# Two cross-attention stages on TensorE: all four row groups of the first scores in one burst

## The diff under test

All 16 heads of the first scores of a sequence are computed in one burst that goes round the four 32-row groups: groups 0 and 1 into the two banks of `s_bank`, groups 2 and 3 into the first two of the banks of the lowered scores (`q_low`). VectorE takes the maxima of `q_low` first and of `s_bank` second. The burst waits until the first two exponentials of the sequence two before are done, and the lowered scores wait for the maximum that frees `q_low`. `qk` and `qm` get a third buffer, `vm` a fourth in the second stage; the order of pieces in a slot is new on every engine. The prologue of each cross-attention starts one slot earlier, the outputs of the second come one slot later, and the experts begin one slot later. Not shown: the placement of the `prob` buffers in the second stage, the waits on the counts that follow from the new buffers, and the order of GpSimd's pieces.

```diff
@@ -203,23 +212,29 @@
         xT = [sb(f"xT{u}", [P, 2, P]) for u in range(2)]
         qk = [sb(f"qk{u}", [P, 2, P]) for u in range(2)]
         qm = [sb(f"qm{u}", [P, 4, P]) for u in range(2)]
-        vm = [sb(f"vm{u}", [P, 4, 4 * 40]) for u in range(3)]
...
         if first:
             turned = [sb(f"turned{u}", [P, 2, 2 * P]) for u in range(2)]
+        qk.append(sb("qk2", [P, 2, P]))
+        qm.append(sb("qm2", [P, 4, P]))
 
 
         if first:
             s_bank = ps("s_bank", [P, 1024])
-            q_bank = [ps(f"q_bank{k}", [P, 512]) for k in range(4)]
+            q_low = ps("q_low", [P, 1024])
+            q_high = [ps(f"q_bank{k}", [P, 512]) for k in (2, 3)]
             y_bank, x_bank = ps("y_bank", [P, 512]), ps("x_bank", [P, 512])
         else:
-            q_bank = [ps(f"q_bank{k}", [P, 512]) for k in range(2)]
+            q_low = ps("q_low", [P, 1024])
             x_bank, y_bank = ps("x_bank", [P, 512]), ps("y_bank", [P, 512])
-            q_bank += [ps(f"q_bank{k}", [P, 512]) for k in (2, 3)]
+            q_high = [ps(f"q_bank{k}", [P, 512]) for k in (2, 3)]
             s_bank = ps("s_bank", [P, 1024])
+        q_bank = [q_low[:, 0:512], q_low[:, 512:1024], q_high[0][:, :], q_high[1][:, :]]
+        first_scores = [s_bank[:, 0:512], s_bank[:, 512:1024], q_bank[0], q_bank[1]]
 
         def wait(eng, name, q, per_seq=1, k=1):
...
@@ -297,16 +312,17 @@
                                   ALU.mult).then_inc(s["ab_ready"], 1)
 
             def row_max(q, half):
-                wait(dve, "scores_ready", q, 2, half + 1)
-                dve.tensor_reduce(negmax[q % 2][:, 8 * half:8 * half + 8],
-                                  s_bank[:, :].rearrange("p (h k) -> p h k", h=8), AX.X, ALU.max,
-                                  negate=True).then_inc(s["max_ready"], 1)
+
+                wait(dve, "scores_ready", q)
+                at, bank = (8, q_low) if half == 0 else (0, s_bank)
+                dve.tensor_reduce(negmax[q % 2][:, at:at + 8], bank[:, :].rearrange("p (h k) -> p h k", h=8), AX.X,
+                                  ALU.max, negate=True).then_inc(s["max_ready"], 1)
 
...
@@ -355,36 +371,35 @@
                 if i == 0:
                     set_up()
                 if first:
+                    if within(i - 2, NSEQ):
+                        row_max(i - 2, 0)
+                        row_max(i - 2, 1)
+                        shifts(i - 2)
                     if within(i - 4, NSEQ):
                         divide(i - 4)
-                    if within(i + 4, NSEQ):
-                        moments(i + 4)
                     if within(i - 5, NSEQ):
                         add_gated(i - 5)
                         z_moments(i - 5)
+                    if within(i + 5, NSEQ):
+                        moments(i + 5)
+                    if within(i - 4, NSEQ):
+                        take_output(i - 4)
+                    if within(i, NSEQ):
+                        rotate(i)
+                else:
                     if within(i - 2, NSEQ):
                         row_max(i - 2, 0)
-                    if within(i - 1, NSEQ):
-                        rotate(i - 1)
-                    if within(i - 4, NSEQ):
-                        take_output(i - 4)
+                    if within(i - 5, NSEQ):
+                        take_output(i - 5)
                     if within(i - 2, NSEQ):
                         row_max(i - 2, 1)
                         shifts(i - 2)
-                else:
+                    if within(i + 5, NSEQ):
+                        moments(i + 5)
+                    if within(i - 5, NSEQ):
+                        z_moments(i - 5)
                     if within(i - 4, NSEQ):
                         divide(i - 4)
-                    if within(i + 4, NSEQ):
-                        moments(i + 4)
-                    if within(i - 2, NSEQ):
-                        row_max(i - 2, 0)
-                    if within(i - 4, NSEQ):
-                        take_output(i - 4)
-                    if within(i - 2, NSEQ):
-                        row_max(i - 2, 1)
-                        shifts(i - 2)
-                    if within(i - 4, NSEQ):
-                        z_moments(i - 4)
 
             return slot
...
@@ -596,43 +613,44 @@
 
             def slot(i):
                 if first:
-                    if within(i - 3, NSEQ):
-                        take_shiftT(i - 3)
                     if within(i, NSEQ):
-                        normal_inputs(i)
-                    if within(i - 2, NSEQ):
-                        take_v(i - 2)
+                        take_xT(i)
+                    if within(i - 1, NSEQ):
+                        take_v(i - 1)
                     if within(i - 10, NSEQ):
                         normal_output(i - 10)
+                    if within(i + 1, NSEQ):
+                        normal_inputs(i + 1)
+                    if within(i - 2, NSEQ):
+                        take_shiftT(i - 2)
+                    if within(i - 3, NSEQ):
+                        exponential(i - 3, 0)
+                    if within(i - 4, NSEQ):
+                        take_gate(i - 4)
+                    if within(i - 3, NSEQ):
+                        exponential(i - 3, 1)
+                        exponential(i - 3, 2)
+                        exponential(i - 3, 3)
+                else:
+                    if within(i - 1, NSEQ):
+                        take_qk(i - 1)
+                        take_v(i - 1)
                     if within(i - 3, NSEQ):
                         exponential(i - 3, 0)
                         exponential(i - 3, 1)
+                    if within(i - 2, NSEQ):
+                        take_shiftT(i - 2)
+                    if within(i - 12, NSEQ + 1):
+                        take_output(i - 12)
+                    if within(i - 3, NSEQ):
                         exponential(i - 3, 2)
-                    if within(i - 4, NSEQ):
-                        take_gate(i - 4)
-                    if within(i - 3, NSEQ):
                         exponential(i - 3, 3)
                     if within(i, NSEQ):
                         take_xT(i)
-                else:
-                    if within(i - 3, NSEQ):
-                        exponential(i - 3, 0)
-                        exponential(i - 3, 1)
-                        exponential(i - 3, 2)
-                        exponential(i - 3, 3)
-                    if within(i - 1, NSEQ):
-                        take_qk(i - 1)
-                        take_v(i - 1)
-                    if within(i, NSEQ):
-                        normal_inputs(i)
-                    if within(i - 10, NSEQ):
-                        normal_output(i - 10)
-                    if within(i - 2, NSEQ):
-                        take_shiftT(i - 2)
-                    if within(i - 11, NSEQ + 1):
-                        take_output(i - 11)
-                    if within(i, NSEQ):
-                        take_xT(i)
+                    if within(i + 1, NSEQ):
+                        normal_inputs(i + 1)
+                    if within(i - 11, NSEQ):
+                        normal_output(i - 11)
 
             return slot
...
@@ -701,37 +719,38 @@
                 pe.matmul(x_bank[:, at:at + P], xT[q % 2][:, 1, :], w[:, 2 * P:3 * P], start=True,
                           stop=True).then_inc(s["v_psum"], 1)
 
-            def scores(q, half):
-                u = q % 2
+            def scores(q):
+                u = q % 3
                 if q == 0:
                     pe.wait_ge(s["setup_step"], 6 * part + 1)
                     if not first:
                         pe.wait_ge(g["swapped"], 64)
-                if half == 0:
-                    wait(pe, "q_ready", q)
-
-                    wait(pe, "shiftT_ready" if first else "shift_ready", q - 1)
-                else:
-                    wait(pe, "max_ready", q, 2, 1)
-                if not first:
-
-                    for b in range(2):
+
+                wait(pe, "shiftT_ready" if first else "shift_ready", q - 1)
+                for b in range(4):
+                    if b == 2:
+
+                        wait(pe, "exp_done", q - 2, 4, 2)
+                        if q == 0 and not first:
+                            glu_wait(pe, "gated_ready", 3, 3)
+                    if not first:
+
                         for i in range(2):
                             src, dst = half_of(i), half_of((i + b) % 2)
-                            pe.matmul(s_bank[dst, 512 * b:512 * b + 512], identb[src, src],
-                                      heads(g["neg_mask"][b][src, q, :]), start=True, stop=False, skip_group_check=True)
+                            pe.matmul(first_scores[b][dst, :], identb[src, src], heads(g["neg_mask"][b % 2][src, q, :]),
+                                      start=True, stop=False, skip_group_check=True)
+                wait(pe, "q_ready", q)
                 for v in range(4):
```

(152 more changed lines are left out.)

11 lines of the change are left out of this document (5 added, 6 removed).

## What the kernel has to compute

```python
x = x + _L0_xattn_ref(_layernorm(x, axis=-1), ctx_1024, ...)   # norms, RoPE, scores + bias, gate
x = x + _L0_ffn_ref(_layernorm(x, axis=-1), ...)
x = x + _L1_xattn_ref(_layernorm(x, axis=-1), ctx_1024, ctx_1024, mask, ...)
x = x + _L1_ffn_ref(_layernorm(x, axis=-1), ...)

# core of both cross-attentions: 16 heads of 8 columns
scores = jnp.einsum('bhqd,bhkd->bhqk', Q, K) / math.sqrt(8)
scores = scores + _temporal_bias(L_q, L_kv)            # first one
scores = jnp.where(mask == 0, jnp.float32(-1e9), scores)  # second one
attn = jax.nn.softmax(scores, axis=-1)
out = jnp.einsum('bhqk,bhkd->bhqd', attn, V)
```

## Baseline

| | |
|---|---|
| time, median of 3 runs | 1519.18 us |
| the profiled execution's own time | 1514.84 us |
| its span in the trace | 1513.1 us |
| PE busy | 1416.5 us (94%) |
| PE weight loads (PEld) busy | 1018.5 us (67%) |
| DVE (VectorE) busy | 1058.1 us (70%) |
| ACT (ScalarE) busy | 941.8 us (62%) |
| POOL (GpSimd) busy | 687.7 us (45%) |
| PE share of the chain that ended last | 30% |
| first scores (line 727), 2048 matmul instructions | 152.2 us busy |
| maxima (line 301), 128 instructions | 156.4 us busy, 1222 ns each; 103.2 us idle before them, 101.7 of it ended by line 727 |
| exponentials (line 571), 256 instructions | 135.4 us busy, 600 ns each; 87.5 us idle before them, ended by line 782 |

### Profiler output for the unedited kernel

The page is one execution under the profiler, slowest core; times in us unless marked ns, Lnnn a source line. Parts: engine busy times, 40 slices in busy tenths (PEclk is TensorE's granted clock), DMA queues, the critical chain, the costliest instruction groups (busy, mean ns, idle before and its releaser), DMA issues. The chain is left out here.

```text
span 1513.1 us, 42222 instructions
## 1 busy us (share of the span) xinstructions
PE 1416.5 (94%) x16630; PEld 1018.5 (67%) x16630; DVE 1058.1 (70%) x2489; ACT 941.8 (62%) x2498; POOL 687.7 (45%) x840
## 2 busy tenths in 40 slices
PE   3999999969999999797999999979899999999999
PEld 2777777746777776564677777656577777766776
DVE  3677777768888887574888888857456566565665
ACT  1455555459898897334889898833365666655433
POOL 3345544459888887114788888712201111000000
PEclk9999999999999999899999999989799999999999
DMA  8100000000000000000000000020200000000000
GB/s 240 49 3 3 3 3 3 3 1 1 5 5 6 6 6 5 4 1 1 1 5 5 6 6 6 5 59 1 57 2 3 2 2 3 3 2 9 15 15 21
DMA packets 36260, 21.88 MB, mean 14 GB/s; under 512 B 13101, under 2 KB 35042, under 8 KB 35810
## 3 DMA queue, kind: packets, MB, share of 16 engines
q1 hardware_dynamic: 36066, 19.19, 4.9%
HBM read 12.91 MB, written 2.10 MB: 10 GB/s over the span
## 5 line engine op out<-in xcount | busy, mean ns | idle before, releaser
L1145 ACT ACTIVATE w_prob_l<-w_score_bank_l,w_bias_l,w_inv_norm_l 128x128 f32<-128x128 f32 x512 | 226.0, 470 | 5.6 <-DVE w_bias_l L1007 5.6
L301 DVE TENSOR_REDUCE n_negmax<-n_s_bank 128x8 f32<-128x1024 f32 x128 | 156.4, 1222 | 103.2 <-PE n_s_bank L727 101.7
L1074 POOL TENSOR_TENSOR w_half_turn_l<-w_raw_l,w_rot_s_l 128x256 f32<-128x256 f32 x256 | 204.8, 830 | 38.0 <-ACT w_raw_l L1117 38.0
L1091 POOL TENSOR_TENSOR w_inv_norm_l<-w_clipped_l,minus_half 128x16 f32<-128x16 f32 x64 | 204.7, 3199 | 5.7 <-ACT w_prob_l L1145 0.6
L571 ACT ACTIVATE n_prob<-n_q_bank 128x512 f32<-128x512 f32 x256 | 135.4, 600 | 87.5 <-PE n_q_bank L782 87.5
L727 PE MATMUL n_s_bank<-n_qk,n_qm 32*128 32x128 f32 x2048 | 152.2, 288 | 0.9 <-DVE n_negmax L301 0.9
L727 PEld LDWEIGHTS n_s_bank<-n_qk,n_qm 32*128 32x128 f32 x2048 | 129.0, 192 | 26.7 <-issue 15.6
L1003 DVE TENSOR_REDUCE w_negmax_l<-w_score_bank_l 128x8 f32<-128x1024 f32 x64 | 78.4, 1225 | 81.4 <-PE w_score_bank_l L1240 81.4
L1197 PE MATMUL w_qk_bank_l<-w_qkv,w_hT_l 128*128 128x512 f32 x256 | 122.9, 603 | 9.2 <-DVE w_rot_l L982 7.1
L1145 ACT ACTIVATION_READ_ACCUMULATOR w_prob_l<-w_score_bank_l,w_bias_l,w_inv_norm_l 128x1 f32 x512 | 112.2, 219 | 0.0
L1668 DVE SCALAR_TENSOR_TENSOR x_all<-x_y,x_weight,x_all 128x128 f32<-128x128 f32 x256 | 72.0, 344 | 50.8 <-PE x_y L1777 50.5
(11 more groups left out here) (211 smaller groups left out, 3572.9 us busy)
## 6 DMA issues: line engine op xcount, KB each, us to landing
x_all<-in_x SPq DMA_DIRECT2D x4, 512.0 KB, 7.2
ctx_all<-in_ctx SPq DMA_DIRECT2D x4, 512.0 KB, 7.3
mask<-in_mask SPq DMA_DIRECT2D x4, 512.0 KB, 6.8
out<-x_all SPq DMA_DIRECT2D x8, 256.0 KB, 2.3
before<-z_all SPq DMA_DIRECT2D x16, 127.0 KB
w_qkv<-in_L_ffn_wqkv SPq DMA_DIRECT2D x2, 768.0 KB
e_w<-in_L_ffn_w SPq DMA_DIRECT2D x2, 512.0 KB
mask<-neg_mask SPq DMA_DIRECT2D x2, 512.0 KB, 5.3
```

What stands on the lines that cost most here:

```text
L301: dve.tensor_reduce(negmax[q % 2][:, 8 * half:8 * half + 8], s_bank[:, :].rearrange("p (h k) -> p h k", h=8), AX.X, ALU.max, negate=True). ...
L1074: last = pool.tensor_tensor(half(half_turn, t), half(raw, 1 - t), table, ALU.mult)
L1091: pool.tensor_tensor(inv_norm[u][:, :], clipped[u][:, :], g["minus_half"][:, 0:2 * WH], ALU.pow).then_inc(s["inv_norm_ready"], 1)
L1145: last = act.activation(prob[u][:, slot, :], score_bank[:, slot * P:(slot + 1) * P], ACT.Exp, scale=inv_norm[u][:, head:head + 1], bias=bi ...
```

## On the chip

New time over old: 0.9645, so faster.

The changed kernel takes 1463.51 us (median of four runs, 1461.99 to 1465.2) beside 1517.41 us for the kernel before on the same chip: ratio 0.9645, 95% interval 0.9623 to 0.9666. It is faster by 54 us; 70 us had been forecast. The profiled execution took 1462.97 us, its span is 1461.2 us, 51.9 us less than before.

What follows compares the result with a forecast made beforehand. TensorE was taken to bound both cross-attention stages. Slot savings of 32 x 1.15 + 32 x 1.2 = 75 us, less about 5 us, gave 1519 - 70 = 1449 us, range 1428 to 1483 us.

Steps and rivals of the forecast that it cites:

- The saving of 1.15 us per sequence from the density of four groups: First scores, both cross-attention stages: a sequence's 32 instructions in one four-group burst take about 1.15 us instead of about 2.3.
- the doubt about weight loads of 61 ns: First scores: 16 loads at 61 ns each might stop the saving; lowered scores load at 39 ns, so taken as matmul pacing.
- The strongest way to a slower kernel: First scores: loads don't overlap (0.35 us saved), borrowed banks wait some 0.5 us a slot; near 1530 us, slower 0.07.
- The second burst's wait for the first maximum also goes: First scores on TensorE: the second burst's wait for VectorE's first maximum, 0.33 us of idle loads, disappears too.
- What takes over is not far below: Next bound: VectorE's pieces about 7.0 us a first-stage slot, exponentials close to scores; slots taken as 7.5 and 7.4 us.
- The sum: Both cross-attention stages over 32 sequences each: 32 x 1.15 + 32 x 1.2 = 75 us, less about 5 us.
- Fill, drain and the later experts: Ends of the stages: about 5 us lost for one more slot of fill and experts starting a slot later.

## Afterwards

### Why the prediction held, and where its sum went wrong

The forecast was 1449 us, in a range of 1428 to 1483 us, with 0.89 for faster; measured were 1463.5 us beside 1517.4 us. The direction and the engine were right and the saving was 16 us smaller than forecast. Two steps of the reasoning were wrong: that a wait of the second burst would be saved on top, and that VectorE would hold the slots next.

**The main cause.** TensorE holds both cross-attention stages (a slot is one sequence's turn in such a stage, counted from input transpose to input transpose), and the 32 matmul instructions of a sequence's first scores now take 1.11 us from start to start instead of two bursts of 1.04 to 1.09 us. In both kernels a row group has eight of the instructions in a burst: 16 from two groups take 1.09 us, 32 from four groups 1.11 us, so two more groups beside the first two cost next to nothing. Two parts of the change do this, about equal. Going round four row groups instead of two: with this alone put back (the 32 instructions round the first two groups, then round the other two), the scores took 1.65 us, each slot 0.55 us more, and the kernel 1502.3 us beside 1512.9 us for the kernel before. Having all 16 heads side by side: with other matmuls between the two pairs of row groups as well, the halves took 1.09 us each again and the first stage's slot went from 8.39 to 8.91 us. 0.55 + 0.53 = 1.08 us a slot, which is what the scores lost in the second stage (1.02 us in the first). Banks of their own for all four groups allow the second part; before, the second half wrote into the banks of the first and stood behind other work until VectorE had read them. In these runs each row group has a bank of its own, so they do not tell whether it is the row groups or the banks that let two halves overlap. The prediction saw only the first part and gave it the whole gain. The Trainium skill, TensorE: Matmul & The Clock Gate, Part 3 (Packing small matmuls), says that TensorE pulls a weight load ahead of running matmuls when it is for a row group that they do not use, so that matmuls of different row groups overlap. The trace agrees: with one pair of groups directly behind the other, the second pair's weight loads and matmuls begin at 212.39 us while the first pair's matmuls run until 212.99 us.

**The saving of 1.15 us per sequence from the density of four groups, and the doubt about weight loads of 61 ns.** Right, a little large: 1.02 us in the first stage and 1.08 us in the second. It had taken 1.16 us for each old burst, the length of a row; from start to start they took 1.04 and 1.09 us. The density was taken from a row that does not show it: the value products are 128*32, all 128 rows and four groups of columns, not of rows. That it carried over was a guess that came true. A row of the kernel before that does go round four row groups is that of the lowered scores:

```profile
206.05 1.14 PE L776 MATMUL n_q_bank<-n_qm,n_qk 32*128 32x512 f32 x8
207.01 0.40 PE L782 MATMUL n_q_bank<-n_shiftT,consts_bf 32*128 32x128 bf16 x16
```

Eight instructions of 512 columns take 0.96 us from start to start there; 32 of 128 columns have as many columns in all, and took 1.11 us. The 32 loads take 1.00 us in the new burst (235.24 to 236.24), 31 ns each, so the 61 ns were indeed pacing by the matmuls. The strongest way to a slower kernel, near 1530 us, rested on loads of that length and on scores that wait for exponentials; the profile after shows one such wait of 0.2 us in all 64 slots.

**"The second burst's wait for the first maximum also goes."** The wait went, and it was worth 0.09 us at most. The 0.33 us were idle time of the weight loads while TensorE still ran the matmuls ahead of them: TensorE was busy for 8.56 of 8.65 us in that slot.

**"What takes over is not far below", VectorE in the first stage, 7.5 us a slot there and 7.4 us in the second.** Wrong in mechanism and size. The slot is 7.84 us, TensorE is busy for 7.83 of it, and 0.48 us more on VectorE in each slot left it at 7.84 us; in the second stage it is 7.55 us. What kept the slots above the forecast is TensorE's own order, which the sum had no term for. Value products and sums, which followed one another before (1.89 us from start to start), now have a projection or transposes between them and take 2.02 us; put side by side again they gave back 0.14 us a slot in the first stage and 0.13 us in the second. The turn of the shifts and the end of the lowered scores cost 0.21 us more in the first stage, and the projections and outputs 0.14 us less. 1.02 - 0.13 - 0.21 + 0.14 = 0.82 us, beside 0.81 us measured; in the second stage 1.08 + 0.12 (masks in one piece) - 0.14 makes 1.06 us. The Trainium skill, TensorEngine Tiling (Array Packing), Key Properties, says that changing the tiling mode, not just the tile, drains TensorE. The seam of 0.90 us between value products and sums, both 128*32, against 1.01 us where a 128*128 matmul follows, agrees with that; no run here changed the mode alone.

**The sum.** The slots of both stages were to give 75 us. At the steady slots they are worth 32 x 0.81 + 32 x 1.06 = 60 us, 15 us less. Fill, drain and the later experts were to cost 5 us; with a span 51.9 us shorter they cost 8 us. Counted from first to last input transpose, the two stages gave 28.5 us (265.6 to 237.1) and 32.1 us (266.2 to 234.1), 60.6 us. This is not all steady slots: 13.2 us of it lie in the first four steps of each stage (31.8 to 24.0 us and 35.4 to 30.0 us), where the prologue is new and a part runs at the lower clock, and some later slots are longer than the usual one. The stretch between the stages grew by 6.2 us (the local layer's first projection comes 3.9 us later after the last input transpose) and the one behind the second by 2.7 us: the experts' first matmul comes 6.3 us later after the last input transpose, and 3.6 us of that come back.

### What to carry to other kernels

Matmuls that contract over 32 rows only are worth putting into one unbroken burst round all four row groups. Here the number of PSUM banks free at once decided whether that could be done. Price the break-up of a burst as well as its density, and take the density from a row with the same kind of groups. When an engine is full, price the seams of a new order too: take start-to-start distances of neighbouring pieces from the trace, and note which neighbours of the same shape the new order parts. Idle weight loads are no idle TensorE; look at the matmul row before a wait is counted as a gain. Judge an experiment by its steady slots at equal granted clock, since the fill of a stage can differ by some us in the clock alone.

### What the runs showed of the hardware

- Two bursts of 16 matmul instructions (32x128 f32, two row groups each) take 1.16 us each alone, and 1.72 us together when nothing stands between them and their row groups (and banks) differ; all 32 in turn round four groups take 1.18 us. These are lengths of rows; from start to start it is 1.09, 1.65 and 1.11 us.
- A bank borrowed for scores is held until its maximum is taken: with the projections between the two halves in the second stage, the scores ended 1.40 us later after their start (3.05 instead of 1.65 us), TensorE sat idle for 0.55 us in the slot shown, and the masks of the lowered scores came 0.74 us later.
- In the kernel after, the same wait appears in single slots only, where VectorE has the experts' sorting to do: the slot from 1226.26 to 1235.22 took 8.96 us instead of 7.55, and TensorE waited 1.21 us for the maximum of `q_low`.
- TensorE's clock makes the fill of a stage vary from kernel to kernel. With the sums right behind the value products, the second burst of first scores took 2.02 us (39.57 to 41.59) instead of the 1.10 us of the kernel after (38.03 to 39.13). With the halves apart, the second stage ran at granted clock 0.50 (1.2 GHz) from 1096 to 1132 us, with TensorE busy for 29.4 of these 36 us.
- In the kernel with the sums behind the value products, TensorE halts for some 0.5 us in four slots of the first stage, in the middle of the bursts that put the bias into the lowered scores. The matmuls go on 2.3 to 2.7 us after a 16 KB packet of the queue that the profile calls "instruction" has begun (104.75 and 107.16 us, 120.85 and 123.23 us, for example). Instructions that came late would explain it; no run tests this, and such packets come every 3 to 8 us anyway.
